# Linear attention: VectorE norms the next batch's keys ahead of the division and the output norm

### Which function is being tuned?

```python
q_prime = relu(split_heads(layernorm(q @ wq) * gamma + beta)) + 1e-6   # 16 heads of 16
k_prime = relu(split_heads(layernorm(k @ wk) * gamma + beta)) + 1e-6
vh = split_heads(layernorm(v @ wv) * gamma + beta)
kv = einsum('bhnd,bhne->bhde', k_prime, vh)
z = 1 / (einsum('bhnd,bhd->bhn', q_prime, k_prime.sum(-2)) + 1e-6)
att = einsum('bhnd,bhde,bhn->bhne', q_prime, kv, z)
out = layernorm(att @ dense_w + dense_b) * gamma + beta
```

### What was edited?

In each turn DVE calls `keys(i + 1)` first, ahead of `divide(i)` and `out_norm(i - 1)`, where it came after both. The order on the other engines, all instructions and all waits stay.

```diff
             def turn(i, first=True, second=True, third=True, past=True):
+                if second:
+                    keys(i + 1)
                 if third:
                     divide(i)
                 if past:
                     out_norm(i - 1)
-                if second:
-                    keys(i + 1)
                 if past:
                     ch.wait()
                     token_stats(i - 1)
```

### Where does the old version spend its time?

One profiled execution on the slowest core, in us unless ns is written; L12 is line 12 of the kernel. 1 busy time (PEld: TensorE's weight loads), 2 busy tenths in 40 slices (PEclk: granted clock), 3 DMA queues, 4 the chain that ended last, 5 costly groups with the idle time before them and its releaser, 6 DMA issues.

```text
span 813.3 us, 11344 instructions
## 1 busy us (share of the span) xinstructions
PE 692.8 (85%) x3532; PEld 437.0 (54%) x3532; DVE 481.5 (59%) x1323; ACT 355.3 (44%) x934; POOL 341.7 (42%) x600
## 2 busy tenths in 40 slices
PE   1989999999999999999974999995877768732798
PEld 1445555555555555555553677774544545631577
DVE  2456576675756667475644566662456666546932
ACT  1365646565564656655541445542534442000122
POOL 4546465574546746455333556544223323100000
PEclk9999999999999999999996999999889997655799
DMA  8900000000000000000000000030000000000003
GB/s 286 288 13 1 1 0 1 1 1 2 1 1 0 1 1 1 1 2 1 1 0 1 1 1 2 1 104 0 1 1 0 1 0 1 1 0 0 0 1 104
DMA packets 17801, 16.79 MB, mean 21 GB/s; under 512 B 4048, under 2 KB 16848, under 8 KB 17744
## 3 DMA queue, kind: packets, MB, share of 16 engines
q1 hardware_dynamic: 16736, 15.55, 5.9%
q10 hardware_dynamic: 1008, 0.53, 0.2%
HBM read 13.99 MB, written 2.10 MB: 20 GB/s over the span
## 4 chain that ended last, share of the span: by engine, by line
PE 78%; DVE 10%; issue 5%; ACT 3%; POOL 3%; DMA 1%; POOLq 0%; SPq 0%; DVEq 0%; ACTq 0%
PE bank L1716 17%; PE bank L1777 8%; PE bank L1803 7%; PE bank L1785 7%; PE bank L1024 5%; PE bank L1812 4%; PE bank L917 4%; PE bank L1764 2%; PE bank L1087 2%; PE bank L939 2%; PE bank L1174 2%; PE bank L962 2%; PE bank L1209 2%; PE bank L1183 2%; PE bank L948 2%
## 5 line engine op out<-in xcount | busy, mean ns | idle before, releaser
L1716 PE MATMUL bank<-arena 128*128 128x512 f32 x256 | 124.7, 612 | 3.8 <-ACT arena L1573 2.6
L1313 POOL TENSOR_TENSOR rnorm<-sumsq,half 128x8 f32<-128x8 f32 x48 | 80.0, 1667 | 4.0
L1716 PEld LDWEIGHTS bank<-arena 128*128 128x128 f32 x256 | 44.5, 193 | 54.6 <-issue 48.2
L1777 PE MATMUL bank<-arena 64*128 64x512 f32 x256 | 72.3, 641 | 1.6 <-ACT arena L1589 1.0
L1318 POOL TENSOR_SCALAR probs<-probs,recip_a 128x512 f32<-128x512 f32 x64 | 44.7, 706 | 66.0 <-DVE recip_a L1452 64.7
L1318 POOL TENSOR_SCALAR scores<-scores,recip_a 128x512 f32<-128x512 f32 x64 | 43.9, 693 | 64.6 <-DVE recip_a L1452 62.5
L1607 ACT ACTIVATE scores<-scores,negmax 128x512 f32<-128x512 f32 x64 | 45.7, 714 | 55.2 <-DVE negmax L1445 55.2
L1607 ACT ACTIVATE probs<-probs,negmax 128x512 f32<-128x512 f32 x64 | 45.8, 721 | 50.6 <-DVE negmax L1445 50.6
L1803 PE MATMUL bank<-probsT,arena 128*64 128x256 f32 x512 | 62.3, 385 | 2.7 <-DVE probsT L1457 1.3
L1445 DVE CUSTOM_DVE_ANT_0 scores<-bank,mask_row 128x512 f32<-128x512 f32 x64 | 41.5, 685 | 32.1 <-PE bank L1777 19.7
L1457 DVE COPY probsT<-bank 128x512 f32<-128x512 f32 x64 | 43.9, 685 | 20.2 <-PE bank L1785 19.2
(11 more groups left out here) (215 smaller groups left out, 1460.8 us busy)
## 6 DMA issues: line engine op xcount, KB each, us to landing
head_tab<-in_head_weights SPq DMA_DIRECT2D x1, 3072.0 KB
c_all<-in_ctx SPq DMA_DIRECT2D x4, 512.0 KB, 9.8
x_all<-in_x SPq DMA_DIRECT2D x4, 512.0 KB, 10.2
head_tab<-in_L_ffn_experts SPq DMA_DIRECT2D x1, 2048.0 KB, 8.2
out<-x_all SPq DMA_DIRECT2D x8, 256.0 KB, 2.1
arena<-in_L_xattn_Wkv SPq DMA_DIRECT2D x2, 512.0 KB, 9.2
h_all<-in_L_xattn_Wq SPq DMA_DIRECT2D x1, 512.0 KB, 8.8
h_all<-in_L_xattn_Wo SPq DMA_DIRECT2D x1, 512.0 KB, 12.5
```

What stands on the lines that cost most here:

```text
L1313: pool_.tensor_tensor(rnorm[:, i, :], sumsq[:, i, :], half[:, 0:HA], ALU.pow).then_inc(a_rn, 1)
L1716: last = pe_.matmul(banks[bank][:, :], xT_a[:, k, P * t:P * t + P], w[:, k, :], start=k == 0, stop=k == ND - 1)
L1777: last = pe_.matmul(banks[2 + jj][:, :], qT_a[rows, b % 2, p, P * qt:P * qt + P], kT_a[rows, b % 2, p, :], start=True, stop=True)
```

### How long did it take before?

| what | us |
|---|---|
| median of 3 runs (lowest to highest) | 815.24 (814.18 to 815.33) |
| the profiled execution's own time | 815.42 |
| its span in the profile | 813.3 |
| PE busy | 692.8 (85%) |
| DVE busy | 481.5 (59%) |
| ACT busy | 355.3 (44%) |
| POOL busy | 341.7 (42%) |
| one turn of the linear attention (616.00 to 633.08): PE, DVE, ACT, POOL busy | 17.08: 12.96, 10.83, 6.74, 5.65 |

### What was predicted before the run?

The prediction took a loop between PE and DVE to set the span. Turns 2 to 5 (3.8 us), 0 (2.6) and 6 (2.5), turn 1 even, gave 8.9 us; with 1 us for the clock, 825 us, range 819.5 to 829.5.

### Faster or slower?

| what | before | after |
|---|---|---|
| median (lowest to highest), us | 815.29 (814.18 to 815.47) | 825.66 (824.56 to 826.68) |
| span of the profiled execution, us | 813.3 | 822.7 |

The account below looks back on a forecast made before the run.

Parts of the forecast that it names:

- Turns 2 to 5: Full turns: division, now behind the keys, becomes PE's last wait; projection starts about 0.95 us later a turn, 3.8 us over four.
- Turn 0: Turn without output norm between division and keys: division ends 3.97 us later, projection starts 2.6 us later.
- Turn 6: Turn with no projection to hide behind: estimated +2.5 us, from 2.06 us of keys and a short wait.
- Turn 1 even: Turn 1 was taken as neither winning nor losing time.
- What moves behind the division costs nothing: Output norm and token statistics on DVE have slack of some us until the projection ends, so their delay costs nothing.
- The clock: A longer PE pause may put the transposes at the lower clock, up to 0.7 us a turn; 1 us added in all.
- The sum: Losses over the turns total 8.9 us, with 1 us more for the clock; time 825 us.
- What would have made the change win: Masked values about 1.7 us earlier relative to the division: full turns win 0.75 us each, turns 0 and 6 near even, about 811 us.

### Why was the prediction right?

The main cause: PE can't go on until the division is done, and the change put the division behind the keys, which wait for ACT's masked values. In turn 3 DVE now idles 2.89 us for the masked values, norms the keys, and divides; PE waits 4.07 us for it before the transposes of the attention. With the keys kept ahead of the output norm but put back behind the division the kernel took 800.01 us, where the kernel before took 816.78 us beside it; with the change's order and the masked values moved ahead of the context copy on ACT it took 815.41 us beside the same kernel before. The change itself takes 825.66 us against 815.29 us, and was forecast at 825 us.

- **Turns 2 to 5: the division becomes the last wait, and the projection starts about 0.95 us a turn later.** Right. In turn 3 the projection starts 9.07 us after the start of the numerators instead of 7.77 us, +1.30 us, of which 0.45 us are transposes at the lower clock (1.11 us, not 0.66 us) and 0.85 us the order. Turns 2 to 5 have 0.81 to 0.87 us by the order alone, 3.4 us together, where 3.8 us were forecast. The division was shorter than taken, 2.64 us (638.09 to 640.73) instead of 2.81 us.
- **Turn 0: the projection starts 2.6 us later.** Right, by 2.58 us (8.61 us after the numerators, not 6.03 us). What the step did not have is that the projection then ran slower: 5.13 us instead of 3.67 us, behind a PE pause of 4.08 us where it had been 1.37 us. So the turn lost 4.05 us.
- **Turn 6: +2.5 us.** Right for the order: the transposes start 6.41 us after the numerators, not 4.00 us, +2.4 us. The turn lost 3.02 us, the rest mostly by slower transposes (1.12 us, not 0.66 us).
- **Turn 1 even.** It won 0.65 us, 0.6 us of it by the order. Before, its division started 0.6 us later against the numerators than in turn 3 (1.79 us, not 1.17 us), and one small step of it (L597) took 1.24 us (0.35 us in turn 3); after, that step took 0.19 us. In both turns the step of before ends within 0.05 us of a step of POOL that runs beside it (L407, which ends at 597.65 and 632.31); whether the one holds up the other was not tried.
- **What moves behind the division costs nothing.** Right as far as tried: with the output norm 2 us later than before, but the division in its old place, the kernel was 2% faster than before, not slower. With the change itself, where the output norm is 3.9 us later, the token scale is ready on POOL at 644.64 in turn 3, and the step that uses it starts at 647.89, so there are 3.2 us of slack left.
- **The clock: 1 us in all, by slower transposes.** Too small. The transposes did run slower, and over turns 0 to 6 they lost 2.2 us. The projections, of which the forecast took no change, together won 0.4 us, a sum of +1.46, -0.49, -0.65, -0.98, +0.54 and -0.24 us for turns 0 to 5; that such scattered terms nearly cancel is luck. With 0.1 us of other work in turn 6 the clock cost about 1.9 us.
- **The sum: 8.9 us for the order and 1 us for the clock.** The order cost 7.8 us (1.1 us less, over half of it in turn 1) and the clock 1.9 us (0.9 us more). The two errors nearly cancel, so that 825 us lies so near 825.66 us is in part luck; the order, its larger part, was forecast by its mechanism.
- **What would have made the change win: masked values some 1.7 us earlier.** Its mechanism was right: with these values moved up on ACT, 1.79 us earlier against the numerators, the projection of turn 3 started 7.11 us after the numerators, 0.66 us before that of the kernel before. Turns 0 and 6 were not near even, though (15.44 and 17.66 us against 12.17 and 15.91 us), so that kernel took 815.41 us and not 811 us.

Where the loss lies was shown by keeping the old order in turns 0 and 6 and having the keys first in turns 1 to 5 alone: 817.55 us beside 816.78 us, 0.2% above the kernel before instead of 1.3%. In turn 0 no output norm stands between the division and the keys, and in turn 6 no projection waits for the keys, so there the move could win little or nothing and cost the full delay of the division.

### What carries over to other kernels?

A wait in front of an engine says which step ends last, not how far that step may move up: before moving it, look at what it waits for itself, and at who waits for the steps that it passes. On an engine that runs its steps in order, a step put at the head of a list hands its own wait to everything behind it. Here the best place was between the two: behind the step with the earliest input and the most urgent reader, ahead of the one with slack, and 2% faster than before.

### What did the runs show of the hardware?

A longer pause of PE can be paid twice, by its own length and by the clock of the projection behind it: in turn 3 a pause of 1.36 us in place of 3.08 us, 1.72 us less, went with a projection 1.70 us shorter. These are windows of turn 3: start and end, length, busy time of PE, PEld (its weight loads), DVE, ACT and POOL, and, as the third number from the right, the mean granted clock (PEclk) as a share of full speed. First before:

```profile
634.18:637.26 3.08, 0.01 (x2) 0.04 (x1) 2.98 (x8) 1.29 (x3) 0.00 (x0) 1.00 0.00 0
637.26:641.50 4.24, 4.24 (x6) 1.78 (x7) 1.11 (x5) 0.00 (x0) 1.76 (x4) 0.60 0.00 0
641.50:642.62 1.12, 1.12 (x5) 0.26 (x5) 0.00 (x0) 0.00 (x0) 0.00 (x0) 1.00 0.00 0
```

then after, where the pause lies ahead of the transposes:

```profile
636.70:640.79 4.09, 0.02 (x1) 0.00 (x1) 3.92 (x9) 1.70 (x6) 0.90 (x2) 0.94 0.00 0
640.79:643.90 3.11, 3.11 (x7) 1.91 (x8) 2.92 (x9) 0.60 (x1) 0.28 (x1) 0.53 0.02 5
643.90:646.29 2.39, 2.39 (x8) 0.83 (x8) 0.00 (x0) 0.00 (x0) 0.69 (x1) 1.00 0.00 0
```

and with the keys between the division and the output norm:

```profile
630.19:631.55 1.36, 0.00 (x0) 0.03 (x1) 1.29 (x4) 1.30 (x3) 0.00 (x0) 1.00 0.00 0
631.55:635.23 3.68, 3.68 (x10) 1.49 (x12) 2.88 (x9) 0.00 (x0) 1.93 (x4) 1.00 0.00 0
```

Behind pauses of 3.08 and 4.09 us the clock is near the lower of its two levels, 1.2 GHz, for some microseconds of work (0.60 over 4.24 us, 0.53 over 3.11 us) and then back at 2.4 GHz; behind this one of 1.36 us it stays full.

But the pause right ahead does not settle it. In turn 1 of the same kernel, with the keys between the division and the output norm, the projection stands behind the same pause and takes 6.71 us, not 3.67 us:

```profile
597.40:599.10 1.70, 0.09 (x1) 0.00 (x0) 1.63 (x4) 1.70 (x6) 0.50 (x1) 1.00 0.00 0
599.10:599.76 0.66, 0.66 (x4) 0.42 (x4) 0.66 (x2) 0.06 (x1) 0.00 (x0) 1.00 0.00 0
599.76:601.12 1.36, 0.00 (x0) 0.03 (x1) 1.29 (x4) 0.60 (x1) 0.00 (x0) 0.74 0.00 0
601.12:607.83 6.71, 6.71 (x10) 2.56 (x12) 2.88 (x9) 0.00 (x0) 2.06 (x4) 0.54 0.01 2
```

There PE had already paused 1.61 us for the division, with only 0.66 us of transposes between the two pauses, and the clock fell within the second (0.74).

The weight loads of the projection of before stand 0.85 us apart at the lower level and 0.43 us at the upper:

```profile
638.71 0.33 PEld L1024 LDWEIGHTS bank<-w_c,arena 128*128 128x128 f32 x1 [0.52 <-issue]
639.56 0.33 PEld L1024 LDWEIGHTS bank<-w_c,arena 128*128 128x128 f32 x1 [0.52 <-issue]
...
641.17 0.19 PEld L1024 LDWEIGHTS bank<-w_c,arena 128*128 128x128 f32 x1 [0.42 <-issue]
641.60 0.19 PEld L1024 LDWEIGHTS bank<-w_c,arena 128*128 128x128 f32 x1 [0.24 <-issue]
```

The Trainium skill ("TensorE: Matmul & The Clock Gate", section "Part 1: The HAM clock gate (the "warmup" mystery)") states that the gate has two rates, 1.2 and 2.4 GHz, that the lower is the default and that activity releases it. The trace agrees on the two rates, with the factor of 2 between 0.85 and 0.43 us; that the lower is the default is not shown by any run here.

The second surprise is how uneven equal turns become. With the change, PE pauses by nearly the same 4.1 us in turns 3 and 4 and yet the projection takes 4.39 us in one and 5.91 us in the other; before, it took 5.37 us in each of turns 2 to 5. With the masked values moved up the pause is 2.57 us, and the projections of turns 2 to 5 take 3.43, 5.13, 3.44 and 5.13 us, as the chain of that kernel has them:

```profile
623.93 3.43 PE bank L1024 x8
...
638.41 5.13 PE bank L1024 x8
...
654.60 3.44 PE bank L1024 x8
...
669.09 5.13 PE bank L1024 x8
```

What decides between the two within one kernel was not tried. The price of a pause near 3 us can't be read from one turn.
